# A convolution loop reordered: scales of x1, choice of experts and ranks at other places of a step, more buffers of rows, and the last batch's chain ahead of side work

### Which function is being tuned?

```python
def attn(x):                          # x is layernorm(x)
    Xf = rfft(x, n=2 * length, axis=1)
    Kf = rfft(K, n=2 * length, axis=1)        # K from log_A, A_imag, C, log_dt
    y = irfft(Xf * Kf.T[None], n=2 * length, axis=1)[:, :length]
    r = x + (y + x * D)
    return layernorm(r) * ln_w + ln_b

def ffn(x):                           # x is layernorm(x)
    z = layernorm(x) * g + b
    logits = einsum('bth,he->bte', z, rW) + rb
    topv, topi = top_k(softmax(logits), 2)
    mask = sum(one_hot(topi, 8) * topv[..., None], axis=-2)
    w = mask / maximum(sum(mask), 1e-8)
    hid = gelu(einsum('bth,ehf->btef', z, W1) + b1)
    outs = einsum('btef,efh->bteh', hid, W2) + b2
    return x + sum(outs * w[..., None], axis=2)

x = x + layernorm(attn(layernorm(x)))
x = x + layernorm(ffn(layernorm(x)))
```

### What does the change do?

Nothing of the arithmetic changes. ScalarE's `renormalise` of a batch is split: the sum of squares (`measure`) stays at the end of the step, the scaled rows zn are written in the next step, after r is scaled. VectorE makes the scales of x1 and searches the logits (`find`) ahead of the scales of r in the next step, and makes the mask (`point`) just behind them; `place` moves behind the first multiplication. TensorE ranks between the two forward transforms, turns between the halves of the inverse, and makes the logits after the second half. Zn has six buffers instead of four, and GpSimd scatters three transfers of a batch in one step and five in the next. The steps number one fewer; in step n = B = 8 VectorE makes r, o and x1 of the last batch ahead of the choice of the batch before, and the residues of the experts' weights come later (`split_low`). The diff, cut: the functions `enlarge`, `rank` and `logits` hold the lines that stood in `step` before; the waits of the DMA queue and of the last `split_low` name the new buffers.

```diff
@@ -83,7 +83,8 @@
     xs = [at(f"xs{b}", [P, 4, H], F32, k * KB) for b, k in enumerate((80, 84, 88, 92, 96, 100, 112, 116))]
     kf = at("kf", [P, 2, KT, H], F32, 104 * KB)
     zn = [at(f"zn{i}", [P, 4, W], F32, 120 * KB + 4 * i * 4 * W) for i in range(2)]
-    zn += [at(f"zn{i}", [P, 4, W], F32, o0 + 4 * (i - 2) * 4 * W) for i in (2, 3)]
+    zn += [at("zn2", [P, 4, W], F32, 64 * KB)]
+    zn += [at(f"zn{i}", [P, 4, W], F32, o0 + 4 * (i - 3) * 4 * W) for i in (3, 4, 5)]
     xn = [at(f"xn{i}", [P, 4, H], F32, k) for i, k in enumerate((o0, 120 * KB, 124 * KB))]
     pm = [at(f"pm{b}", [P, 2, 2, H], F32, k) for b, k in enumerate(
         (48 * KB, 52 * KB, 56 * KB, 60 * KB, o0 + 4 * KB, o0 + 8 * KB, 72 * KB, 76 * KB))]
@@ -233,7 +234,7 @@
     def steps(step):
-        for n in range(-1, B + LAG):
+        for n in range(-1, B + 2):
             step(n)
     def gate(eng):
@@ -284,7 +285,11 @@
     def buf(b):
-        return b % 2 if b < 6 else b - 4
+        return (0, 1, 2, 3, 0, 1, 4, 5)[b]
+    def sent(b):
+        return 128 * (1 + (b in (4, 5)))
     def live(t):
         return not isinstance(t, int) or 0 <= t < TILES
...
@@ -499,7 +504,7 @@
             evacuate(1)
             normalise(2, 1)
-            def renormalise(row):
+            def measure(row):
                 act.wait_ge(sem("x1_mean"), row.b + 1)
                 for k in range(4):
@@ -507,21 +512,35 @@
...
+            def renormalise(row):
                 act.wait_ge(sem("st_x1"), row.b + 1)
                 if row.b < 2:
                     act.wait_ge(sem("pm_ready"), 2 * B)
-                elif row.b < 6:
-                    act.wait_ge(sem(f"scattered{row.par}"), 64 * (row.b - row.par))
-                elif row.b == 6:
-                    act.wait_ge(sem("fwd_mm"), 2 * B)
+                elif row.b in (4, 5):
+                    act.wait_ge(sem(f"scattered{buf(row.b)}"), sent(row.b - 4))
+                else:
+                    act.wait_ge(sem("fwd_mm"), (0, 0, 2, 10, 0, 0, 12, 16)[row.b])
                 nc.scalar.copy(zn[buf(row.b)][:, :, H], tok[:, row.b])
                 for k in range(4):
                     last = nc.scalar.activation(zn[buf(row.b)][:, k, 0:H], xs[row.b][:, k],
                                                 ACT.Identity, bias=rs[:, 3, 4 + k:5 + k], scale=rs[:, 3, k:k + 1])
                 last.then_inc(sem("zn_ready"), 1)
+            def enlarge(row):
...
             def split_high(e):
                 act.wait_ge(sem(f"in_w{e}"), 32)
+                if e == 4:
+                    act.wait_ge(sem(f"scattered{buf(2)}"), sent(2))
                 nc.scalar.copy(ws[:, e, 0], w_raw[e][:, :]).then_inc(sem("w_high"), 1)
             def step(n):
@@ -533,16 +552,8 @@
                         last = nc.scalar.activation(r[:, k], r[:, k], ACT.Identity, bias=rs[:, 2, 4 + k:5 + k],
                                                     scale=rs[:, 2, k:k + 1])
                     last.then_inc(sem("r_norm"), 1)
-                if tail.live:
...
-                for e in HIGH.get(n, ()):
-                    split_high(e)
+                if tail.live and n <= B:
+                    renormalise(tail)
                 if cur.live:
                     act.wait_ge(sem("o_mean"), cur.b + 1)
                     for k in range(4):
@@ -550,13 +561,21 @@
                                                     accum_out=mv[1][:, k, 1:2])
                     last.then_inc(sem("var1"), 1)
                     sigma(cur, 1)
+                if tail.live and n <= B:
+                    enlarge(tail)
+                for e in HIGH.get(n, ()):
+                    split_high(e)
                 if inv.live:
                     act.wait_ge(sem("inv_mm"), inv.b + 1)
                     if not inv.first():
                         act.wait_ge(sem("r_ready"), inv.b)
                     nc.scalar.copy(s_sb[:, :, :], iv[1].rearrange("p (j h) -> p j h", j=2)).then_inc(sem("s_copied"), 1)
                 if cur.live:
+                    measure(cur)
+                if n == B:
                     renormalise(cur)
+                    split_high(6)
+                    enlarge(cur)
             act.wait_ge(sem("kf_mm"), 1)
             for u in range(2):
@@ -844,11 +863,21 @@
                 dve.wait_ge(sem(f"sd{slot}"), row.b + 1)
                 return V.reciprocal(rs[:, slot, 0:4], sd[:, slot, :])
+            def scales_x1(row):
+                do(inverse(row, 3))
+                V.tensor_tensor(rs[:, 3, 4:8], mv1[:, row.b, :, 0], rs[:, 3, 0:4], ALU.mult).then_inc(sem("st_x1"), 1)
             def split_low(e):
                 dve.wait_ge(sem("w_high"), e + 1)
                 V.tensor_tensor(ws[:, e, 1], w_raw[e][:, :], ws[:, e, 0].bitcast(F32), ALU.subtract).then_inc(sem("w_low"), 1)
             def choose(row):
+                find(row)
+                point(row)
+            def find(row):
                 dve.wait_ge(sem("lg_mm"), row.b + 1)
                 lgs = route(row.b)[1][:, 0:32].rearrange("p (k e) -> p k e", k=4)
@@ -858,6 +887,9 @@
...
+            def point(row):
                 do(V.tensor_copy(mif[:, :, :], mi[:, :, 0:2].rearrange("p t c -> p c t")))
                 for c in range(2):
                     last = V.tensor_tensor(oh[:, c], iota8[:, 0].unsqueeze(1).to_broadcast([P, 4, E]),
@@ -875,7 +907,7 @@
...
-                    dve.wait_ge(sem(f"scattered{row.par}"), 64 * min(row.b - row.par, 6))
+                    dve.wait_ge(sem(f"scattered{buf(row.b - 2)}"), sent(row.b - 2))
                 V.tensor_copy(zn[buf(row.b)][:, :, H + 1], mif[:, 1])
                 with nc.allow_low_precision(reason="one term of each sum is not zero, and it is a whole number"):
                     V.tensor_reduce(pos[row.par][:, :, :], prod[:, :, :, :], AX.X, ALU.add).then_inc(sem("pos_ready"), 1)
@@ -890,16 +922,24 @@
                     V.tensor_tensor(r[:, 2:4], c, s_sb[:, :, :], ALU.subtract).then_inc(sem("r_ready"), 1)
                     dve.wait_ge(sem("r_ready"), cur.b + 1)
                     stats(lambda k: r[:, k], 2)
-                if last_tail.live and n != B + 1:
-                    place(last_tail)
-                if cur.live:
+                    if n < B:
+                        if tail.live:
+                            scales_x1(tail)
+                        if last_tail.live:
+                            find(last_tail)
                     do(inverse(cur, 2))
                     V.scalar_tensor_tensor(rs[:, 2, 4:8], mv[2][:, :, 0], -1.0, rs[:, 2, 0:4], ALU.mult,
                                            ALU.mult).then_inc(sem("st_r"), 1)
+                    if n < B:
+                        if last_tail.live:
+                            point(last_tail)
+                    else:
+                        scales_x1(tail)
+                        choose(last_tail)
                 if nxt.live:
                     mult(nxt, 0)
-                if n == B:
-                    choose(tail)
+                if last_tail.live and n <= B:
+                    place(last_tail)
                 if cur.live:
                     dve.wait_ge(sem("r_norm"), cur.b + 1)
@@ -913,7 +953,7 @@
                 if nxt.live:
                     mult(nxt, 1)
                 if n == B:
-                    place(tail)
+                    split_low(3)
                 if cur.live:
                     do(inverse(cur, 1))
                     V.tensor_tensor(xb[:, cur.b], mv[1][:, :, 0], rs[:, 1, 0:4], ALU.mult).then_inc(sem("st_o"), 1)
@@ -926,11 +966,15 @@
                     V.tensor_scalar(mv1[:, cur.b, :, 0], st[:, 3, 0, 0:4], -1.0 / H, None, ALU.mult).then_inc(sem("x1_mean"), 1)
                 for e in LOW.get(n, ()):
                     split_low(e)
-                if tail.live and n != B:
+                if n == B:
                     choose(tail)
-                if cur.live:
-                    do(inverse(cur, 3))
-                    V.tensor_tensor(rs[:, 3, 4:8], mv1[:, cur.b, :, 0], rs[:, 3, 0:4], ALU.mult).then_inc(sem("st_x1"), 1)
+                    scales_x1(cur)
+                    place(tail)
+                    split_low(4)
+                    split_low(5)
+                if n == B + 1:
+                    choose(tail)
+                    place(tail)
             statistics(0)
             statistics(1)
...
@@ -1124,21 +1168,25 @@
             def step(n):
                 nxt, cur, tail, last_tail = (Row(n, k) for k in (1, 0, -2, -LAG))
+                last = Row(n, -LAG - 1)
                 if cur.live and cur.b:
                     if cur.b > 1:
-                        pool.wait_ge(sem("st_x1"), cur.b - 1)
+                        pool.wait_ge(sem("x1_mean"), cur.b - 1)
                     combine(cur, 1)
-                if last_tail.live and n != B + 1:
-                    scatter(last_tail, 0, 5)
+                if last.live and n <= B:
+                    scatter(last, 3, 8)
                 if nxt.live:
                     if nxt.b > 1:
```

(87 more changed lines are left out.)

### What did one profiled run look like?

How to read it: one execution, slowest core, us unless ns; L and a number is a source line. 1 busy time by engine, 2 the same in 40 slices (tenths; PEclk the granted TensorE clock), 3 DMA queues, 4 the chain that set the end, 5 groups by cost and what they waited for, 6 DMA issues and landing times. The chain is left out here.

```text
span 615.5 us, 12632 instructions
## 1 busy us (share of the span) xinstructions
PE 516.5 (84%) x2927; PEld 428.5 (70%) x2928; DVE 462.6 (75%) x1412; ACT 347.2 (56%) x751; POOL 223.3 (36%) x195
## 2 busy tenths in 40 slices
PE   0379899869979778978999999999999999957850
PEld 0139888759868664444798888888888988945640
DVE  6999787997886963873687787777778777732885
ACT  6982755654855568431555555555555555561584
POOL 0000666237676773662132232232322322332410
PEclk9997999989989979869999999999999999986995
DMA  6206600101111788245622222222222222119923
GB/s 162 114 0 246 233 1 1 69 2 70 43 53 43 275 269 285 98 142 134 184 79 70 68 86 68 68 86 68 68 77 77 69 78 76 60 43 366 351 103 136
DMA packets 37261, 69.59 MB, mean 113 GB/s; under 512 B 7568, under 2 KB 23696, under 8 KB 36720
## 3 DMA queue, kind: packets, MB, share of 16 engines
q1 hardware_dynamic: 30752, 51.48, 25.9%
q0 software_dynamic: 6480, 17.77, 8.1%
HBM read 42.02 MB, written 27.21 MB: 112 GB/s over the span
## 5 line engine op out<-in xcount | busy, mean ns | idle before, releaser
L1157 POOL DMA_INDIRECT y_rows<-y_sb,dst x71 | 74.7, 1052 | 195.9 <-DVE y_sb L1043 138.6
L1349 PE MATMUL psum<-ws,z_hl 128*128 x426 | 117.3, 410 | 2.0 <-DVE z_hl L1020 2.0
L1368 PE MATMUL psum<-ws,h_hl 128*128 x852 | 115.9, 285 | 0.1
L1368 PEld LDWEIGHTS psum<-ws,h_hl 128*128 128x128 f32 x852 | 103.5, 189 | 0.3 <-issue 0.3
L1121 POOL DMA_INDIRECT z_rows<-zn,pos x64 | 73.3, 1146 | 39.8 <-DVE pos L881 23.2
L1349 PEld LDWEIGHTS psum<-ws,z_hl 128*128 128x128 f32 x426 | 75.2, 188 | 17.1 <-issue 3.0
L595 ACT CAST h_hl<-psum 128x512 fp32r<-128x512 f32 x71 | 41.7, 587 | 72.5 <-PE psum L1358 72.4
L1028 DVE TENSOR_TENSOR hb<-psum,b1r 128x512 f32<-128x512 f32 x71 | 49.1, 692 | 35.3 <-issue 33.8
L587 ACT ACTIVATE z_f<-psum,gb 128x128 f32<-128x128 f32 x142 | 57.0, 452 | 16.7 <-PE psum L1336 14.7
L601 ACT ACTIVATE hg<-hb 128x512 f32<-128x512 f32 x71 | 44.9, 632 | 36.1 <-DVE hb L1028 35.8
L1224 PE MATMUL psum<-pm,ft 128*128 128x256 f32 x256 | 60.2, 395 | 0.4 <-DVE tmp L840 0.4
(11 more groups left out here) (207 smaller groups left out, 887.7 us busy)
## 6 DMA issues: line engine op xcount, KB each, us to landing
z_in<-z_rows SPq DMA_DIRECT2D x71, 129.0 KB
w_raw<-in_dram SPq DMA_DIRECT2D x16, 512.0 KB, 5.6
ya<-y_rows SPq DMA_DIRECT2D x16, 512.0 KB, 5.6
xs<-in_dram SPq DMA_DIRECT2D x8, 512.0 KB, 5.7
x_dram<-xs SPq DMA_DIRECT2D x8, 512.0 KB
out_dram<-acc SPq DMA_DIRECT2D x8, 512.0 KB, 2.6
b1r<-in_dram SPq DMA_DIRECT2D x8, 256.0 KB
x1m<-x_dram SPq DMA_DIRECT2D x4, 512.0 KB
```

What stands on the lines that cost most here:

```text
L1157: pool.indirect_dma_start(y_rows, bass.IndirectOffsetOnAxis(ap=dst[q][:, 0:1], axis=0), y_sb[q][:, :], None).then_inc(sem(f"y_out{q}"), 16)
L1349: last = TE.matmul(ps_h[q], z_hl[q][:, a, k], w_at(e1, c, k * F, F), start=n == 0, stop=n == 5)
L1368: last = TE.matmul(ps_y[q], h_hl[q][:, a, k], w_at(e2, c, 1024 + k * H, H), start=n == 0, stop=n == 11)
```

### What were the times without the change?

| | |
|---|---|
| median of 3 runs | 616.25 us (614.77 to 616.66) |
| profiled execution, its own time | 617.41 us |
| its span | 615.5 us |
| TensorE matmuls busy | 516.5 us (84%) |
| VectorE busy | 462.6 us (75%) |
| ScalarE busy | 347.2 us (56%) |
| GpSimd busy | 223.3 us (36%) |

### What happened to the run time?

Faster: a run takes 2.6% less time than it did.

The changed kernel takes 600.49 us (median of 4 runs, 599.66 to 601.08) against 616.45 us for the kernel before (4 runs): ratio 0.9744, 95% interval 0.9719 to 0.9768, about 16 us faster.

The account below looks back on a forecast made before the run. The prediction took TensorE, idle while waiting for VectorE, to bound the convolution loop. From 616.25 us it took 12 us for the loop and 4 us for the tail, giving 600 us, between 592 and 609 us.

Parts of the forecast that it names:

- What bounds the loop: Convolution loop: TensorE sets the time, idle about 19 us waiting for VectorE's mask and for zn or pos.
- A wait of about 1 us a step stays: Convolution loop: mask needs about 6.7 us, TensorE has 5.7 us of other work, so about 1 us may stay.
- VectorE becomes the bound at 18.5 us: Convolution loop: VectorE, busy 18.09 of 20 us in one stretch, is the next bound at about 18.5 us a step.
- The loop gives 12 us: Convolution loop: fewer TensorE waits and faster clock after them gain 12 us; stalls had cost some 4 us of clock.
- The tail's chain shortens by 8 us, of which the scatters leave 4: Last batch before the experts: its chain gets about 8 us shorter, but only 4 us are counted as gain.
- The scatters queue on GpSimd: Before the experts: scatters of the three last batches, 8 each, queue beside weight and bias loads, limiting the gain to 4 us.
- The way to the other side: VectorE takes over the waits, last scatters pile up against DMA traffic; no gain, 618 us; chance of slower 0.04.

### Why was the prediction right in its sum, and where its terms missed?

The forecast was 600 us (592 to 609), and the changed kernel took 600.49 us, 16 us less than the kernel before. Two of its terms missed, in opposite directions: the loop, from 109 us to the end of the last inverse transform, gave 3.2 us less than forecast, and the tail, from there to the experts' first matmul, 2.7 us more. That they cancel to half a microsecond is luck.

- **What bounds the loop: TensorE, standing for VectorE's mask.** Right, but only half of it. The main cause of the gain in the loop is two edits that work together. The rank stands behind a forward transform that covers the mask: that alone, in the kernel before, gave 5.0 of the 16 us (612.5 us, steps of 18.53 us). And VectorE no longer waits for the deviation of x1 ahead of r and the mask (12.1 us in four waits before, none after): with the scales of x1 put back at the end of VectorE's step in the changed kernel, the whole gain was gone (616.68 us, steps of 20.3 us against 18.04). With the rank alone put back ahead of both transforms it was worse than before (623.31 us, steps of 24 us), for in the new order the mask comes 6.7 us behind the inverse and not 3.5. The forecast read TensorE's waits and missed VectorE's, two of 4.08 us, which lay one step ahead of them. The two waits are not independent: with the rank alone moved, that of VectorE shrank to 0.72 us a step. No run moved the scales of x1 alone in the kernel before, so what they give by themselves stays open.

- **A wait of about 1 us a step stays, and VectorE becomes the bound at 18.5 us.** The first was right (0.72 us). The second was not: of the full step of 18.04 us TensorE is busy for 17.3 us and VectorE for 15.9, so TensorE is the bound. A step of 18.5 us in which VectorE is busy for 17.3 is what the rank's move alone gives. The forecast took 18.09 of 20 us as VectorE's work, but 1.6 us of that stretch was an addition held up by GpSimd (xb, 1.75 us instead of 0.16), and in the changed kernel no such addition is held up.

- **The loop gives 12 us.** It gave 8.8. This term was sized too large. TensorE's waits fell from 19.2 only to 15.1 us, because the ends of the pipeline kept theirs: 2.6, 3.0 and 2.7 us in the first steps, and 4.3 us where the last batch's inverse has no forward transform ahead of it to cover the mask. The clock gave about 2.7 us (some 4 us forecast; the granted clock in the loop went from 0.93 to 0.97), and 2.1 us are logits that merely moved behind the last inverse, into the tail.

- **The tail's chain shortens by 8 us, of which the scatters leave 4.** The chain from the last inverse to the last batch's positions fell from 38.9 to 30.9 us, 8.0 as forecast. What came out at the experts' start was 6.7 us: the term was 2.7 us too small. With the last batch's affine step put back behind the choice before it, in the changed kernel, VectorE stood 8.96 us for logits, the tail got 11.5 us longer and the kernel took 611.72 us; so the new tail needs the last batch's precedence. How much of the 6.7 us it gave is not shown by this, since the old tail was only 6.7 us longer than the new: the filler matmuls and the order of the other work were set differently there.

- **The scatters queue on GpSimd.** Right: the last batch's scatters now start about 3 us after its positions are there, where GpSimd had waited 3.75 us for them before. With VectorE's residue of weights 5 moved in between mask and positions, the positions came 1.0 us later and still almost 3 us ahead of these scatters. But the queue is not the whole bound: 4.9 us of work put into it moved the experts' start by 2.7 us only, for the last scatter then landed sooner after its issue, 2.0 us against 3.8. What makes it slow to land is not shown by a run of its own, but the traces of all eight kernels give an order. Where its issue ended 4.6 to 4.7 us after SyncE began to issue the eight transfers of zero rows (three kernels, the one before among them), VectorE's wait for it ended 4.4 to 4.8 us later; at 5.9 to 7.2 us (four kernels, the changed one among them) 2.8 to 3.8 us later; at 11.8 us, with the work put into the queue, 2.0 us later. That is in line with a delay by those transfers; no run took them away. The packets of the changed kernel all end by 268.5 us, and what the 2.1 us from there to 270.61 us are stays open. The Trainium skill, "DMA: Bandwidth & Descriptors", section "SWDGE vs HWDGE vs iDMA", says that GpSimd's transfers and those of the other engines' queues are served in turn inside each DMA engine; no run here shows the turns themselves.

- **The way to the other side, 618 us with loop and tail giving nothing**, did not happen: VectorE, busy for 15.9 us of a full step of 18.04 us, had room for the search ahead of the scales of r, and of the 8.0 us by which the tail's chain got shorter the scatters kept back 1.3 us, not all.

### What carries over to other kernels?

When TensorE waits for a small result of VectorE, look also at what VectorE waited for just before: here up to 4.1 us at a time for a deviation from ScalarE, and putting it back cost the whole gain. Moving the consumer behind work that covers it and giving the producer a new order are two changes: the first alone gave a third of the time gained, and all of the change but the first was slower than no change. In a pipeline's last step put the last batch's chain ahead of its predecessor's side work, and count the waits of the first and last steps apart from those of the full steps: there is nothing to cover them.

### What did the runs show of the hardware?

An addition of 4 columns on VectorE (xb, two inputs from SBUF) took ten times as long when GpSimd was in its combination, as the timelines show. With the rank alone moved in the kernel before:

```profile
163.69 1.29 POOL L1106 TENSOR_TENSOR yf<-yf,tmp 128x512 f32<-128x512 f32 x1
164.91 1.28 POOL L1108 TENSOR_TENSOR yf<-yf,tmp 128x512 f32<-128x512 f32 x1
```

```profile
164.48 1.75 DVE L919 TENSOR_TENSOR xb<-mv,rs 128x4 f32<-128x4 f32 x1
```

It ended only when both combinations had (166.2 us). It took 1.75 us in 4 of 8 steps there, in 2 of 8 in the kernel before, and 0.16 us in all 8 in the changed kernel, where GpSimd's combinations end just ahead of it (165.61 us, xb at 165.91). The reverse is in the changed kernel: the combination took 3.24 us instead of 1.27 beside VectorE's weight residues.

```profile
112.21 5.55 DVE L873 TENSOR_TENSOR ws<-w_raw,ws 128x2048 fp32r<-128x2048 f32 x2
112.38 3.24 POOL L1150 TENSOR_TENSOR yf<-yf,tmp 128x512 f32<-128x512 f32 x1 [2.37 <-DVE mv L966]
```

The Trainium skill, "Advanced Engine Details and Errata", section "GPSIMD Details", says that GpSimd shares a read and a write interface with VectorE and conflicts with its instructions that have two inputs from SBUF. The trace agrees, in both directions. How much of the gain these 1.6 us gave stays open: no run took them away alone.

GpSimd's scatters fit it too. In the kernel before and the changed one they take 0.96 us each for the most part, and each that took 1.5 us or more overlapped an operation of VectorE with two inputs in SBUF: 1.7 to 1.9 us beside the affine step's 128x1024 multiplication, 1.9 to 2.8 us beside a residue of weights, 1.5 us beside a 128x576 comparison (in the changed kernel's tail above, 2.75 us at 243.51, beside the two residues that begin at 243.15). These lie in the queue that sets the start of the last batch's scatters; no run moved the residues away from it, so what that would give is open.
